# A recurrence kernel's columns put in order of step, then chunk, with the convolution folded into the projection

### What does this kernel compute?

```python
proj = einsum('btd,od->bto', x, W_in)                  # gate, value_raw, params
xp = pad(value_raw, K - 1 zeros in front)              # K = 4
value = silu(dw_bias + sum(xp[:, k:k + T, :] * dw_weight[:, k] for k in range(K)))
bc = einsum('bti,oi->bto', value, W_bc).reshape(B, T, H, 4, N)
bc = bc / (sqrt(sum(bc * bc, -1)) + EPS)               # Bz, Bx, Cz, Cx
def step(z, s):                                        # for each token
    S = 1 / (1 + dt * k + dt * dt * A)
    z = S * (z - dt * A * s + dt * (Bz * u))
    s = s + dt * z + dt * (Bx * u)
    return einsum(Cz, z) + einsum(Cx, s)
y = (y + skip * value) * silu(gate);  out = y @ W_out.T
```

### Which lines change?

The columns of a block are ordered by step, then group, then chunk: `ZS`, `AB`, `pd` and `pi` become `[step, column]`, and the token columns of the projected input are stored by step, then chunk, so that raw values come out of TensorE in that order. `E` and `C` keep group, step, chunk; the transposes and the score and output matmuls read them with a step of 8 words. The scan still wants rows of steps: it works in the same memory seen as rows, and ScalarE turns its result with a copy and with the output of its exponential. The convolution is folded into the projection: four weight tiles (projection times tap), each applied to the input shifted by one step, which is a shift of 8 columns with a halo in front of each block.

```diff
@@ tiles @@
-        pd = sb("pd", [P, GC, L + 1])
-        pi = sb("pi", [P, GC, L + 1])
-        AB = sb("AB", [P, 2, GC, L + 1])
-        ZS = sb("ZS", [P, 2, 2, GC, L + 1])
+        xn_pad = sb("xn_pad", [P, NB, HALO + TB])
+        w_conv = sb("w_conv", [P, KC, DI])
+        pd = sb("pd", [P, L + 1, GC])
+        pi = sb("pi", [P, L + 1, GC])
+        AB = sb("AB", [P, 2, L + 1, GC])
+        ZS = sb("ZS", [P, 2, 2, L + 1, GC])
...
+        def over_time(x):
+            return x.rearrange("p (g l c) -> p g l c", l=L, c=CH)
+        def steps(x, gh, first):
+            return x[:, first:first + L, HG * gh:HG * gh + HG].rearrange("p l (g c) -> p g l c", c=CH)
@@ value_gate (TensorE) @@
-                for half in range(2):
-                    mm = pe.matmul(ps[:, 6 + k, ...], w_in[:, col:col + P], xnT[:, bass.ts(b, TB)], ...)
+                    for half in range(2):
+                        for tap in range(KC):
+                            mm = pe.matmul(ps[:, 6, TB * half:TB * half + TB], w_conv[:, tap, P * half:P * half + P],
+                                           xn_flat[:, CH * tap:][:, bass.ds(b * (HALO + TB), TB)],
+                                           start=(tap == 0), stop=(tap == KC - 1))
@@ scores (TensorE); outputs likewise reads C_rows @@
-    mm = pe.matmul(ps[rows, 4 + bank, L * m:L * m + L], E[rows, comp, gc, :], C[rows, comp, gc, :], ...)
+    mm = pe.matmul(ps[rows, 4 + bank, L * m:L * m + L], E_rows[rows, comp, gc // CH, gc % CH, :],
+                   C_rows[rows, comp, gc // CH, gc % CH, :], ...)
@@ d_copies, inverse_products (ScalarE) @@
-                    act.activation(bt[:, HG * gh:HG * gh + HG, 1:], slot3(gh), ACT.Copy)
+                    act.activation(d_rows_of[:, HG * gh:HG * gh + HG, 1:].rearrange("p (g c) l -> p g l c", c=CH),
+                                   over_time(slot(gh)), ACT.Copy)
...
                 act.wait_ge(pd_ready, b + 1)
-                act.activation(bt[:, :, 1:], pd[:, :, 1:], ACT.Ln)
+                act.activation(pd[:, :, :], pd_rows.rearrange("p a l -> p l a"), ACT.Copy).then_inc(pd_turned, 1)
+                act.activation(d_rows_of, pd_rows, ACT.Ln)
...
-                act.activation(pi[:, :, 1:], bt[:, :, 1:], ACT.Exp, scale=-1.0)
+                act.activation(pi[:, :, :].rearrange("p l a -> p a l"), d_rows_of, ACT.Exp, scale=-1.0)
@@ values_out, front (ScalarE) @@
-                act.activation(VR[:, :, KC - 1:], ps[:, 6, :]..., ACT.Copy)
+                    act.activation(V[:, half, :], ps[:, 6, TB * half:TB * half + TB], ACT.Silu, bias=...)
@@ spread_states (ScalarE) @@
-                act.activation(junk[:, :], one[:, :], ACT.Silu)
@@ coefficients (VectorE) @@
-                dve.tensor_tensor_scan(pd..., bt..., ...)
+                dve.tensor_tensor_scan(pd_rows.rearrange("p a l -> p (a l)"), d_rows_of.rearrange("p a l -> p (a l)"), ...)
...
-                dve.wait_ge(pd_ready, b + 1)
+                dve.wait_ge(pd_turned, b + 1)
@@ recursion (VectorE): two_ways indexes [step, columns] @@
-            v = tile[:, which, :, r, at] if len(tile.shape) == 5 else tile[:, which, r, at]
+            v = tile[:, which, :, at, r] if len(tile.shape) == 5 else tile[:, which, at, r]
@@ convolution (VectorE): taken out, with its place in the recursion @@
-            own = {4: convolution, 12: turn_values, 15: lambda b: row_scales(b, 0)}
-            last = {1: ..., 2: lambda b: skipped(b - 1), 3: ..., 9: ...}
+            own = {12: turn_values, 15: lambda b: row_scales(b, 0)}
+            last = {1: ..., 3: ..., 9: ...}
@@ b_operand (VectorE) @@
+                    dve.memset(d_rows_of[:, :, 0], 0.0).then_inc(zero_col, 1)
@@ turn_b (VectorE) @@
-                    dve.transpose(ET[:, comp, r].rearrange("p a l -> p (a l)"),
-                                  E[:, comp, r].rearrange("p a l -> p (a l)"))
+                    dve.transpose(raw[:, comp, gh].rearrange("p (g c l) -> p (g c) l", g=4, l=L),
+                                  E[:, comp, gh].rearrange("p (g l c) -> p g c l", l=L, c=CH))
@@ operands (VectorE) @@
-                operands(b, lambda b: residual(b - 1))
+                operands(b, lambda b: (residual(b - 1), skipped(b)))
```

More of the change, by code:

```diff
@@ L44 @@
 HG = GC // 2
+HU = HG * L
+HALO = (KC - 1) * CH
 TT = T // P
@@ L82, in mixer_kernel @@
         ln_rstd = sb("ln_rstd", [P, TT])
-        xnT = sb("xnT", [P, T])
-        x1 = xnT[:, :].rearrange("p (i d) -> p i d", d=DM)
+        xn_pad = sb("xn_pad", [P, NB, HALO + TB])
+        xn_flat = xn_pad[:, :, :].rearrange("p b t -> p (b t)")
+        x1_flat = xn_flat[:, 0:T]
+        x1 = x1_flat.rearrange("p (i d) -> p i d", d=DM)
         x4 = sb("x4", [P, TB])
         xt = sb("xt", [P, 2, DM])
-        raw = sb("raw", [P, NQ, GC, L])
+        raw = sb("raw", [P, NQ, 2, HU])
         x4b = sb("x4b", [3 * NH, TB], BF16)
@@ L106, in mixer_kernel @@
         part = sb("part", [P, 2, 2, G, CH])
-        E = sb("E", [P, 2, GC, L])
-        C = sb("C", [P, 2, GC, L])
-        VR = sb("VR", [P, 2, TB + KC - 1])
+        E = sb("E", [P, 2, 2, HU])
+        C = sb("C", [P, 2, 2, HU])
+        kraw_all = sb("kraw_all", [P, 2, 512])
+        st_all = sb("st_all", [P, 3, 2 * G * DH])
+        VR = sb("VR", [P, TB])
         V = sb("V", [P, 2, TB])
@@ L115, in mixer_kernel @@
         vb = sb("vb", [P, 2, 2, G, 4 * DH])
[L116 to L124, removed]
+        VT = E[:, 1, 1, HU // 2:].rearrange("p (a c l) -> p a c l", a=2, l=L)
+        rt_hi = VR[:, :].bitcast(BF16)[:, 0:TB]
+        rt_mid = VR[:, :].bitcast(BF16)[:, TB:2 * TB]
+        raw_flat = raw[:, :, :, :].rearrange("p q h u -> p q (h u)")
+        kraw = [kraw_all[:, gh].rearrange("p (a m) -> p a m", m=4 * DH) for gh in range(2)]
+        st_t, st_z, st_s = (st_all[:, i].rearrange("p (k g d) -> p k g d", k=2, g=G) for i in range(3))
         kin = raw_flat[:, 2, 0:1024].rearrange("p (c k g d) -> p c k g d", c=CH, k=2, g=G)
@@ L127, in mixer_kernel, with by_chunk_rows @@
         st = [hist[:, c] for c in range(CH)] + [carry]
[L128 to L137, removed]
+        GM = raw_flat[:, 0].rearrange("p (a l) -> p a l", l=L)
+        E_rows = E[:, :, :, :].rearrange("p k h (g l c) -> p k (h g) c l", l=L, c=CH)
+        ET = raw_flat[:, 0:2].rearrange("p k (a l) -> p k a l", l=L)
+        C_rows = C[:, :, :, :].rearrange("p k h (g l c) -> p k (h g) c l", l=L, c=CH)
+        sq = C[:, :, 1]
+        VD = E[:, 1, 1, 0:HU // 2]
+        def over_time(x):
+            return x.rearrange("p (g l c) -> p g l c", l=L, c=CH)
+        def by_chunk_rows(x):
+            return x.rearrange("p (g c l) -> p g l c", l=L, c=CH)
+        def steps(x, gh, first):
+            return x[:, first:first + L, HG * gh:HG * gh + HG].rearrange("p l (g c) -> p g l c", c=CH)
+        ln_stats = VR[:, 0:TT * 6].rearrange("p (i s) -> p i s", s=6)
+        xT4 = raw_flat[:, 0]
+        xres = raw_flat[:, 2]
+        xsplit = [raw_flat[:, 1].bitcast(BF16)[:, T * k:T * k + T] for k in range(2)]
+        xsplit.append(raw_flat[:, 3].bitcast(BF16)[:, 0:T])
         xin = E[:, 0].rearrange("p a b -> p (a b)").rearrange("p (i d) -> p i d", d=DM)
@@ L177, in mixer_kernel @@
         pd_ready = sem("pd_ready")
+        pd_turned = sem("pd_turned")
+        zero_col = sem("zero_col")
         ln_ready = sem("ln_ready")
@@ L263, in mixer_kernel @@
         block = ctx.enter_context(nc.Block())
-        head = [(w_in, a["w_in"]), (ident, a["ident"]), (coef, a["sel"]), (a_ch, a["A_ch"]), (conv_w, a["conv_w"]),
-                (conv_b, a["conv_b"]), (skip, a["skip"])]
+        head = [(w_in, a["w_in"]), (ident, a["ident"]), (coef, a["sel"]), (a_ch, a["A_ch"]), (conv_b, a["conv_b"]), (skip, a["skip"])]
         rest = [(band, a["band"]), (causal, a["causal"]), (w_out, a["w_out"])]
-        NHEAD = len(head) + 5
+        NHEAD = len(head) + 6
         NREST = len(rest) + 2
@@ L277, in _ @@
             sp.dma_start(dt_bias[:, :], a["dt_bias"].partition_broadcast(P)).then_inc(head_loaded, 16)
+            sp.dma_start(w_conv[:, :, :].rearrange("p k i -> p (k i)"),
+                         a["conv_w"].partition_broadcast(P)).then_inc(head_loaded, 16)
             for r in range(0, P, NH):
@@ L354, in value_gate @@
                     pe.wait_ge(normed, 8 * b + 2)
-                elif not isinstance(b, int) or b:
-                    pe.wait_ge(normed, 8 * b - 6)
-                for half in range(2):
-                    col = DI * k + P * half
-                    mm = pe.matmul(ps[:, 6 + k, TB * half:TB * half + TB], w_in[:, col:col + P],
-                                   xnT[:, bass.ts(b, TB)], start=True, stop=True)
+                    for half in range(2):
+                        col = DI + P * half
+                        mm = pe.matmul(ps[:, 7, TB * half:TB * half + TB], w_in[:, col:col + P],
+                                       xn_flat[:, HALO:][:, bass.ds(b * (HALO + TB), TB)], start=True, stop=True)
+                else:
```

(102 more changed lines are left out.)

76 lines of the change are left out of this document (33 added, 43 removed).

### Where does the old version spend its time?

How to read it: one execution, slowest core, us unless ns; L and a number is a source line. 1 busy time by engine, 2 the same in 40 slices (tenths; PEclk the granted TensorE clock), 3 DMA queues, 4 the chain that set the end, 5 groups by cost and what they waited for, 6 DMA issues and landing times.

```text
span 1194.9 us, 37072 instructions
## 1 busy us (share of the span) xinstructions
PE 765.1 (64%) x15696; PEld 585.4 (49%) x15696; DVE 1039.6 (87%) x1944; ACT 491.2 (41%) x1022; POOL 443.1 (37%) x514
## 2 busy tenths in 40 slices
PE   3359444886359554895468654894468753894278
PEld 3346234665356444664356433663356542663266
DVE  5799999969998799969998799969999799979851
ACT  2246333553245433562335333463335433463043
POOL 1000745145160654135260653236260562326530
PEclk9969665995579765896669765995669865896579
DMA  5100000000000000000000000000000000000001
GB/s 213 59 1 1 7 2 4 2 0 14 4 2 1 12 3 3 2 1 14 4 3 1 12 3 4 2 1 14 3 4 1 3 11 3 2 1 26 3 4 36
DMA packets 10173, 14.43 MB, mean 12 GB/s; under 512 B 2208, under 2 KB 8496, under 8 KB 9616
## 3 DMA queue, kind: packets, MB, share of 16 engines
q1 hardware_dynamic: 10000, 11.93, 3.0%
HBM read 9.25 MB, written 2.49 MB: 10 GB/s over the span
## 4 chain that ended last, share of the span: by engine, by line
issue 44%; POOL 23%; DVE 22%; PE 5%; ACT 4%; DMA 1%; POOLq 1%; DVEq 0%; SPq 0%; ACTq 0%
POOL E L775 4%; DVE pd L872 3%; POOL E L780 3%; POOL raw L805 3%; DVE C L982 2%; POOL raw L808 2%; POOL raw L800 2%; DVE ZS L920 2%; POOL C L785 2%; DVE raw L865 2%; DVE rec_t L916 2%; DVE pi L889 2%; DVE AB L887 2%; POOL pi L783 1%; POOL E L777 1%
## 5 line engine op out<-in xcount | busy, mean ns | idle before, releaser
L391 PE MATMUL ps<-V,w_bc 128*128 128x256 f32 x1024 | 239.0, 388 | 17.2 <-DVE AB L894 17.2
L391 PEld LDWEIGHTS ps<-V,w_bc 128*128 128x128 f32 x1024 | 193.9, 194 | 55.7 <-issue 29.8
L775 POOL TENSOR_TENSOR E<-raw,ZS 128x1024 f32<-128x1024 f32 x16 | 51.3, 3203 | 418.8 <-DVE raw L982 418.8
L916 DVE TENSOR_TENSOR rec_t<-AB,ZS 128x128 f32<-128x128 f32 x512 | 192.2, 419 | 0.7
L450 PE MATMUL ps<-C,E 32*32 32x32 f32 x8192 | 117.0, 226 | 117.0 <-issue 84.7
L920 DVE TENSOR_TENSOR ZS<-ZS,rec_t 128x128 f32<-128x128 f32 x512 | 186.1, 419 | 0.0
L450 PEld LDWEIGHTS ps<-C,E 32*32 32x32 f32 x8192 | 107.1, 138 | 135.0 <-issue 135.0
L404 PE MATMUL ps<-C,band 128*32 128x256 f32 x512 | 127.0, 398 | 22.0 <-DVE YG L1053 21.4
L720 ACT ACTIVATE vb<-raw 32x128 f32<-32x128 f32 x256 | 78.5, 307 | 152.3 <-POOL raw L808 86.3
L975 DVE TENSOR_TENSOR raw<-raw,ps 128x1024 f32<-128x1024 f32 x64 | 76.4, 1214 | 59.5 <-PE ps L377 59.5
L468 PE MATMUL ps<-ub,raw 128*32 128x32 f32 x2048 | 33.1, 242 | 131.6 <-DVE raw L1037 70.6
(11 more groups left out here) (159 smaller groups left out, 1615.5 us busy)
## 6 DMA issues: line engine op xcount, KB each, us to landing
w_bc<-in_w_bc SPq DMA_DIRECT2D x2, 2048.0 KB, 9.7
x_scratch<-raw SPq DMA_DIRECT2D x1, 1024.0 KB, 3.9
xt<-in_x SPq DMA_DIRECT2D x8, 128.0 KB, 2.1
out_y<-C SPq DMA_DIRECT2D x4, 256.0 KB, 2.2
x<-x_scratch SPq DMA_DIRECT2D x7, 128.0 KB, 2.2
coef<-in_sel SPq DMA_DIRECT2D x1, 512.0 KB, 4.3
w_bc<-in_w SPq DMA_DIRECT2D x2, 256.0 KB, 2.9
x4b_scratch<-raw SPq DMA_DIRECT2D x3, 128.0 KB, 2.2
```

What stands on the lines that cost most here:

```text
L391: mm = pe.matmul(slot(k % 2)[:, TB * g4:TB * g4 + TB], w_bc[:, half, col:col + P], V[:, half, :], start=(half == 0), stop=(half == 1))
L775: pool.tensor_tensor(E[:, 0, r], raw[:, 0, r], S[:, 1, r, 0:L], ALU.mult).then_inc(ec_pool, 1)
L916: dve.tensor_tensor(rec_t[:, gh], m, two_ways(ZS, *src, r), ALU.mult).then_inc(rec_m, 1)
```

### How long did it take before?

| | before |
|---|---|
| median of 3 runs | 1195.83 us (1195.64 to 1198.43) |
| the profiled execution, its own time | 1196.73 us |
| its span | 1194.9 us |
| VectorE (DVE) busy | 1039.6 us, 87% |
| TensorE matmul (PE) busy | 765.1 us, 64% |
| TensorE weight load (PEld) busy | 585.4 us, 49% |
| ScalarE (ACT) busy | 491.2 us, 41% |
| GpSimd (POOL) busy | 443.1 us, 37% |
| mean granted TensorE clock | 0.756 of full speed |

### Faster or slower?

The edit cost 3.0% of the run time.

The changed kernel takes 1231.51 us (median; 1231.37 to 1233.72) against 1195.89 us before: ratio 1.0297, 95% interval 1.0279 to 1.0315, slower by 35.6 us. The prediction had 1203 us, in a range of 1170 to 1235: slower was the likelier direction (0.51 against 0.39), the forecast was 7 us of added time, and the measured time lies 28.5 us above it.

The account below looks back on a forecast made before the run. VectorE was taken to bound most of each of eight blocks, except around the recursion, where ScalarE stalls. Per block 7.4 us added less 6.5 us gained gave 0.9 us, 7 us in all: 1203 us, range 1170 to 1235.

Parts of the forecast that it names:

- the likelier direction: Whole kernel: slower was given 0.51, faster 0.39, same 0.10.
- What bounds the recursion: Recursion: ScalarE stalls 7.76 us for turned values; of some 15 us less VectorE work, 6.5 us a block is gained.
- What adjacent words give a recursion operation: VectorE's recursion: adjacent elements save about 0.09 us for each of 1024 operations, 11.5 us a block.
- The adjacent operation of 279 ns: VectorE: 128 adjacent elements take 279 ns, against 419 ns for a recursion operation with steps of 33 words.
- Copy and exponential at 4 us together: ScalarE between scaling and recursion: turning copy, 1.9 us if adjacent, and strided exponential together add 4 us a block.
- the 1.91 us of the logarithm: ScalarE's coefficients: an adjacent turning copy ahead of the logarithm would cost 1.9 us like its neighbours.
- The transposes: VectorE's operands: four transposes a block reading with a step of 8 words add 2.5 us in all.
- The sum: Per block: 7.4 us added on VectorE's path, 6.5 us gained, so 0.9 us more, 7 us in all.
- skip product: VectorE's path between scaling and recursion: the skip product moves here and adds 0.9 us a block.

### Why the prediction had the direction and missed the size

**The measured outcome.** The kernel went from 1195.9 to 1231.5 us because VectorE waits in every block for two instructions of ScalarE that turn the data between rows of steps and rows of columns, between scan and recursion, and they run at half speed: with both reading and writing adjacent words and all instructions kept, it took 1199.0 us, 31.5 us less. A table load exposed by their order costs 11.5 us (1219.8 us with the load ahead of the scan), the transposes' step of 8 words 20.6 us (1210.1 us with adjacent reads), and the copy itself, at the 1.96 us that it takes when adjacent, some 16 us by estimate. Against that stand 6.7 us a block gained in the recursion, some 50 us in all.

**What bounds the recursion: right.** The prediction said that VectorE's shorter recursion could only be cashed through the waits behind it, 6.5 us a block of some 15 us of work saved. The stage fell from 62.97 to 56.28 us, 6.7 us, while VectorE's busy time in it fell by 13.4 us. With eight operations like the convolution's added again, 30 us of work, the time did not move (1231.5 us). And in the old layout, gating and turning the values three and four steps earlier took 1164.4 us, 31.4 us less, without a faster instruction. One thing was not seen: TensorE waited too, 21.4 us, for the gated outputs.

**What adjacent words give a recursion operation: right.** 0.09 us each was forecast. The means fell from 419 to 331 and 327 ns. Where GpSimd is idle, two take 0.48 us instead of 0.68 and follow one another every 0.20 instead of 0.295 us, before and after:

```profile
621.34 0.69 DVE L916 TENSOR_TENSOR rec_t<-AB,ZS 128x128 f32<-128x128 f32 x2
621.93 0.69 DVE L920 TENSOR_TENSOR ZS<-ZS,rec_t 128x128 f32<-128x128 f32 x2
```

```profile
112.94 0.48 DVE L952 TENSOR_TENSOR rec_t<-AB,ZS 128x128 f32<-128x128 f32 x2
113.35 0.48 DVE L956 TENSOR_TENSOR ZS<-ZS,rec_t 128x128 f32<-128x128 f32 x2
```

The adjacent operation of 279 ns that the forecast started from was one of another kind, statistics of 128 elements, and the 0.09 us were already less than that difference.

**Copy and exponential at 4 us together: the step that failed, and the main error.** The prediction added 4 us a block for the turning copy and the strided exponential. The copy took 4.03 us and the exponential 1.85 us more than before, 5.9 us a block. Where the 4 us came from is not said; a slowdown in the ratio of 419 to 279, as was charged for the transposes, gives 3.8 us. But that ratio is of a short operation, in which the elements are the smaller part: adjacent products take 1225 ns for 1024 elements and 2292 ns for 2048, about 1.04 ns each, so by estimate 128 elements are 0.13 of the 0.28 us. Charged by the element, the same two figures give an excess of 1.1 ns each, for 2112 elements 2.3 us in each of the two instructions, and with the copy's own 1.9 us that makes 6.5 us, near the 5.9 measured.

**A table load left out.** The prediction read the 1.91 us of the logarithm and not what stood ahead of it. Before, the load of its table fell into ScalarE's wait for the scan. The new copy is now the first instruction after that wait, and the load comes right ahead of the logarithm, behind the copy: 1.28 us a block in the open. The Trainium skill, in "ScalarE: Activation LUTs", section "Step-by-step: what each stage is for", says that the compiler places the load right before the ACTIVATE that needs it; the trace agrees, at 748.74 us. With both, the coefficients grew by 7.2 us where 4 were forecast.

**The transposes: forecast 2.5 us a block, measured 3.1 in duration and 2.6 in time.** 1988 instead of 1214 ns, four times. The 20.6 us that adjacent reads give back are less than the 24.8 us of duration; a step behind them, the addition to the roots, lasts 4.0 us longer in that run.

**The sum.** The forecast was 4 us in the coefficients, 3.4 us in the operands (transposes and skip product) and 6.5 us back in the recursion, so 0.9 us a block. One block measured 7.2, 3.5 and 6.7 us, so 4.0 us: the miss lies in the coefficients alone. Six of the block lengths grew by 4.1 us each. The first grew by 8.7 us, because there VectorE waits 6.0 us for TensorE's sums after its faster recursion; the prediction had counted it like the others. Ahead of the first scan lie 2.3 us more: ScalarE's copies into the scan, now written with a step of 33 words, take 2067 instead of 1024 ns, and VectorE waits 5.1 us for them. The direction came out right, but it hung on a balance of 0.9 us between 7.4 and 6.5 us, and such a balance owes something to luck.

**TensorE's strided matmuls: no part.** Reading weights and moving operand with a step of 8 words made the score matmuls 239 ns instead of 222, 31 us of busy time; with adjacent reads the kernel took 1230.3 us, within the noise of the changed one. Whether the projection with four taps costs anything was not tried.

### What carries over to other kernels?

A change of layout moves a stride, it does not remove it: list each instruction that will now read or write across it, and ask of each whether an engine waits for it. Here the stride left an engine that had come to be waited on less, and went to one that sits between two stages of the path. And before speeding up a busy engine inside a stage, look at what other engines wait for in the middle of that stage: bringing those two pieces forward was worth 31 us, where the whole new layout lost 35.6. And carry the price of a stride over by the element, not as the ratio of a short operation to another.

### What did the runs show of the hardware?

In this kernel fp32 elements a step of 8 words or more apart cost 0.7 to 1.0 ns more each in six instructions, on reads and on writes. Excess over the adjacent form of the same instruction, worked out from the groups' means:

- VectorE's transposes reading with a step of 8 words: (1988 - 1214) / 1024 = 0.76 ns;
- VectorE's product of the values, writing with 32 words: (1047 - 684) / 512 = 0.71 ns;
- ScalarE's turning copy reading with 33 words: (4026 - 1963) / 2112 = 0.98 ns;
- ScalarE's exponential writing with 64 words: (3763 - 1962) / 2112 = 0.85 ns;
- ScalarE's copy into the scan writing with 33 words: (2067 - 1024) / 1024 = 1.02 ns;
- ScalarE's Silu of the gate writing with 32 words: (1057 - 597) / 512 = 0.90 ns.

The second and the last two compare with the kernel before; they were not run by themselves. A seventh paid less: VectorE's skip product, which now also writes with 32 words, lasts 430 ns against 344 ns at its shortest before, 0.34 ns an element. Runs of 8 adjacent words cost VectorE nothing: its products of `raw` and `pd` stayed at 1225 ns.

The Trainium skill, in "SBUF — State Buffer", section "Door 1: The DMA port swizzle", says that memory is read in lines of 16 bytes, that two hits in a line are needed for full speed, and that fp32 may be strided by up to 4 words for free. The trace agrees as far as it goes: steps of 8, 32, 33 and 64 words touch a new line for every element, and the six instructions of the list pay, writes too. No run here tries a step between 2 and 7.

A matmul that loads and streams 32 columns with a step of 8 words lasts 17 ns more than 222 (8%), its weight load 153 instead of 135 ns. Several run at once, so the busy time says more: 143.2 instead of 111.8 us for 8192 of them, 28% more.
